# A decoder layer on eight cores: the causal mask moved into VectorE's maximum pass, the subtraction to GpSimd, and a new order of work

## The chip, the cores and the metric

The kernel runs on the 8 cores of one Trainium2 chip. Each core computes four of the 32 batches with the same program and other data; nothing passes between the cores. The metric is device microseconds of the slowest core, the median of several runs. The profile shows one execution, on its slowest core (core 1). Engines: PE is TensorE's matmul, PEld its weight load, DVE VectorE, ACT ScalarE, POOL GpSimd, SP the queue that issues the DMAs.

## The reference

One decoder layer on `x` (32 x 112 x 256) with a context of 32 x 375 x 256, all fp32, 16 heads of 16 channels:

```
q = x@Wq+bq ; lat = gelu(x@Wkd+bkd); lat = lat[..., :64]+lat[..., 64:]; k, v = split(lat@Wku+bku)
a = softmax(where(causal, q@k.T/4, -inf)) ; x = layernorm(x + (a@v)@Wo+bo)
q = x@Wq2+bq2 ; k, v = split(ctx@Wkv+bkv)
a = softmax(q@k.T/4 - slope_h*|key-query-(375-112)|) ; x = layernorm(x + (a@v)@Wo2+bo2)
p = softmax(x@router.T) ; two best of 8 experts, weights p/(sum+1e-6)
x = layernorm(x + sum_k w_k*(x@expert_k + p_k))
```

## The kernel before

A core takes its four batches b = 0..3 through three parts. **Self attention:** `latent`, `keys_self`, `queries_self`, `values_self` project a batch; `scores_self(b)` makes the scores of 16 heads as four strips r of four heads (each 112 x 448, one PSUM bank); the softmax makes `probs_s[r]`; `turned_self(b, r)` transposes it on PE, `take_self` copies the result out of PSUM, `weighted_self` multiplies by the values, and `out_self_turned`, `att_self`, `att_self_turned`, `out_self`, `residual_self`, `norm_self`, `x1_turned` finish the part. **Cross attention** does the same with 375 keys, in four quads j of four heads: `keys_cross`, `values_cross`, `queries_cross`, `scores_cross(b, j)`, `max_cross`, `exps_cross`, `turned_cross(b, j, c)` over three chunks c of keys, `take_cross`, `weighted_cross`, `out_cross`, `norm_cross`. **Experts:** `x2_turned` and `x2_rest` split x2 into two fp32r parts (high and rest); `router` makes the logits; `experts_pair(b, n)` multiplies with two experts of which the weights too are split (`weights(k)`: ACT makes the high part, POOL the rest), and DVE sums.

Of the kernel before, what the change touches and what calls it, by code (L numbers as in the profile page):

```python
# [18 lines left out]
LATENT2 = 128  # L19
# [21 lines left out]
    ("atr_s", 0): 1, ("atr_s", 1): 1, ("atr_s", 2): 1, ("atr_s", 3): 1, ("atr_x", 0): 7, ("atr_x", 1): 2,  # L41
    ("atr_x", 2): 3, ("atr_x", 3): 1, ("ks", 0): 0, ("ks", 1): 3, ("ks", 2): 2, ("ks", 3): 2, ("kx", 0, 0): 6,
    ("kx", 0, 1): 3, ("kx", 1, 0): 5, ("kx", 1, 1): 3, ("kx", 2, 0): 4, ("kx", 2, 1): 1, ("kx", 3, 0): 1,
    ("kx", 3, 1): 4, ("lat", 0): 1, ("lat", 1): 2, ("lat", 2): 2, ("lat", 3): 0, ("logits", 0): 0,
    ("logits", 1): 4, ("logits", 2): 2, ("logits", 3): 2, ("moe", 0, 0): 7, ("moe", 0, 1): 1, ("moe", 0, 2): 2,
# [1175 lines left out]
```

## Time and profile before

| | |
|---|---|
| median of 3 runs | 166.46 us (164.88 to 169.21) |
| the profiled execution | 165.81 us; span of its slowest core 164.0 us |
| PE busy | 150.1 us (92%) |
| PEld busy | 108.4 us (66%) |
| DVE busy | 107.1 us (65%) |
| ACT busy | 100.3 us (61%) |
| POOL busy | 31.4 us (19%) |

The span runs from the first to the last instruction of a core; the profiled execution's own time is 1.8 us above it. The busy shares are means over stages that differ: loads and the first projections until about 18 us, self attention mixed with the first cross scores until about 66, cross attention with the first experts until 142, the last experts and the last norm behind that.

### The profile page before, as it was taken

To read this page: it belongs to the slowest core of one execution; us is meant where nothing else is said; L and a number is where in the kernel's file an instruction comes from. 1 tells how busy PE (TensorE), PEld (TensorE's weight loads), DVE (VectorE), ACT (ScalarE), POOL (GpSimd) and SP (SyncE) were. 2 spreads that over 40 slices of the span, in tenths; PEclk is the share of its full clock that TensorE was granted. 3 is DMA by queue.
4 is the path that set the end of the run, shared out by engine and by line. 5 is a ranking of instruction groups with operands and counts; after the bars stand their busy time and mean duration, and the time that the engine had idled before them with its cause. 6 is when DMAs were issued, how large, how long until landed. Compare 5 with 4: busy or idle time off the path is not lost.

```text
span 164.0 us, 4075 instructions; the slowest of 8 cores (159.6 to 164.0 us)
## 1 busy us (share of the span) xinstructions
PE 150.1 (92%) x1456; PEld 108.4 (66%) x1456; DVE 107.1 (65%) x348; ACT 100.3 (61%) x225; POOL 31.4 (19%) x50
## 2 busy tenths in 40 slices
PE   6669989999998989999999999999999999889940
PEld 2457767688867667677656667787666676667720
DVE  1021832887868887496686576758866684678892
ACT  3030486773879799899868499297678876410100
POOL 8000101102018602640010004011102010131311
PEclk9965999999999999999999999999999999999998
DMA  3799999600290080000000000000100000010000
GB/s 98 171 288 220 242 228 226 151 4 0 43 335 7 9 326 22 0 0 4 2 0 4 0 2 4 0 4 0 30 0 4 0 4 0 0 32 4 25 5 28
DMA packets 4660, 10.34 MB, mean 63 GB/s; under 512 B 512, under 2 KB 2672, under 8 KB 4640
## 3 DMA queue, kind: packets, MB, share of 16 engines
q1 hardware_dynamic: 4640, 10.08, 22.9%
q8 instruction: 12, 0.20, 0.5%
q14 instruction: 8, 0.07, 0.1%
HBM read 9.62 MB, written 0.46 MB: 61 GB/s over the span
## 4 chain that ended last, share of the span: by engine, by line
PE 76%; DMA 9%; ACT 5%; issue 4%; DVE 2%; SPq 2%; POOL 1%; POOLq 0%; ACTq 0%; DVEq 0%
PE bank L361 19%; PE bank L517 13%; PE bank L368 11%; PE bank L530 8%; PE bank L507 7%; DMA w_stage<-in_w_staged_dram 5%; DMA columns_sb<-in_columns_dram 4%; PE bank L437 3%; PE bank L349 2%; PE bank L355 2%; PE bank L427 2%; PE bank L423 2%; PE bank L404 2%; PE bank L448 2%; PE bank L558 2%
## 5 line engine op out<-in xcount | busy, mean ns | idle before, releaser
L918 DVE CUSTOM_DVE_ANT_0 lowered_x<-bank,alibi_sb 112x375 f32<-112x375 f32 x64 | 31.5, 545 | 8.2 <-PE bank L507 7.6
L731 ACT ACTIVATE probs_x<-lowered_x,nmax_x 112x375 f32<-112x375 f32 x64 | 35.1, 601 | 0.9 <-DVE nmax_x L918 0.9
L646 ACT ACTIVATE probsT_x<-bank 128x448 f32<-128x448 f32 (+1 forms) x42 | 22.4, 542 | 13.4 <-PE bank L517 13.0
L517 PE MATMUL bank<-columns_sb,probs_x 112*128 112x112 f32 (+1 forms) x192 | 27.9, 270 | 0.9 <-ACT probsT_x L646 0.4
L517 PEld LDWEIGHTS bank<-columns_sb,probs_x 112*128 112x128 f32 (+1 forms) x192 | 21.6, 156 | 8.6 <-issue 5.4
L1096 POOL TENSOR_TENSOR rstd<-veps,minus_half 112x1 f32<-112x1 f32 x12 | 6.7, 561 | 54.9 <-DVE veps L886 54.9
L530 PE MATMUL bank<-probsT_x,v_x 128*32 128x112 f32 (+1 forms) x384 | 15.1, 266 | 0.0
L507 PE MATMUL bank<-k_x,q_x 32*112 32x375 f32 x128 | 14.4, 519 | 0.1
L368 PE MATMUL bank<-wexp_hi,x2T_lo 128*112 128x512 f32 x32 | 13.6, 425 | 0.0
L850 DVE TENSOR_REDUCE nmax_s<-bank 112x4 f32<-112x448 f32 x16 | 9.1, 617 | 6.6 <-PE bank L427 6.6
L1005 DVE SCALAR_TENSOR_TENSOR acc<-bank,coefficients,acc 112x256 f32<-112x256 f32 x20 | 8.8, 479 | 6.1 <-PE bank L368 5.8
L368 PE MATMUL bank<-wexp_lo,x2T_hi 128*112 128x512 f32 x32 | 12.6, 394 | 0.0
L368 PE MATMUL bank<-wexp_hi,x2T_hi 128*112 128x512 f32 x32 | 12.5, 391 | 0.0
L361 PE MATMUL bank<-xwkv,ctxT 128*128 128x256 f32 (+1 forms) x48 | 12.4, 381 | 0.0
L530 PEld LDWEIGHTS bank<-probsT_x,v_x 128*32 128x32 f32 (+1 forms) x384 | 8.3, 109 | 5.5 <-issue 1.4
L361 PE MATMUL bank<-ctxT,xwkv 128*128 128x375 f32 x32 | 11.6, 485 | 0.0
L1090 POOL TENSOR_TENSOR wexp_lo<-w_stage,wexp_hi 128x1024 fp32r<-128x1024 f32 x4 | 9.5, 2372 | 5.0 <-ACT wexp_hi L643 4.9
L361 PEld LDWEIGHTS bank<-xT,w_first_sb 128*128 128x128 f32 x48 | 7.9, 240 | 2.6 <-DMA w_first_sb<-in_w_first_dram 1.9
L437 PE MATMUL bank<-columns_sb,probs_s 112*112 112x112 f32 x64 | 8.8, 265 | 0.8 <-ACT probs_s L682 0.8
L361 PE MATMUL bank<-xT,w_first_sb 128*128 128x112 f32 x48 | 8.3, 326 | 1.0 <-DMA w_first_sb<-in_w_first_dram 0.8
L859 DVE TENSOR_TENSOR probs_s<-bank,nmax_s 112x448 f32<-112x448 f32 x16 | 9.2, 615 | 0.0
L1112 POOL TENSOR_TENSOR x_in<-x_in,bias_rows_sb 112x256 f32<-112x256 f32 x4 | 2.9, 726 | 31.5 <-DMA x_in<-in_x_dram 31.5
(107 smaller groups left out, 250.6 us busy)
## 6 DMA issues: line engine op xcount, KB each, us to landing
alibi_sb<-in_alibi_dram SPq DMA_DIRECT2D x4, 656.2 KB, 17.4
w_stage<-in_w_staged_dram SPq DMA_DIRECT2D x4, 512.0 KB, 5.6
ctxT<-in_ctx_turned_dram SPq DMA_DIRECT2D x4, 375.0 KB, 5.8
w_outs_sb<-in_w_outs_dram SPq DMA_DIRECT2D x1, 768.0 KB, 9.0
xwkv<-in_w_kv_dram SPq DMA_DIRECT2D x1, 512.0 KB, 7.5
xT<-in_x_turned_dram SPq DMA_DIRECT2D x4, 112.0 KB, 6.6
...
```

The lines of the kernel that those rows point to most:

```text
L361: mm = pe.matmul(dst, lhsT(g), rhs(g), start=(g == 0), stop=(g == HALF - 1))
L368: mm = pe.matmul(dst, lhsT(l, g), rhs(r, g), start=(g == 0 and l == 1), stop=(g == HALF - 1 and l + r == 0))
L437: mm = pe.transpose(dst[0:T, j * T:(j + 1) * T], probs_s[r][:, j * T:(j + 1) * T], eye_f[0:T, 0:T])
L507: pe.matmul(dst[r][0:T, 0:KEYS], q_x[b % 2][row:row + STRIP, head, m, :], k_x[b % 2][row:row + STRIP, m, :], start=True, stop=True)\
L517: mm = pe.transpose(dst[0:kn, r * T:(r + 1) * T], probs_x[quad % 2][:, r, k0:k0 + kn], eye_f[0:T, 0:T])
L530: mm = pe.matmul(held["ot", b][row:row + STRIP, j * T:(j + 1) * T], v_x[b % 2][0:kn, c, m * HEADS // 2 + 2 * r + head, :], probsT_x[quad % ...
L646: return nc.scalar.activation(dst, src, ACT.Copy)
L731: nc.scalar.activation(probs_x[quad % 2][:, r, :], lowered_x[quad % 2][:, r, :], ACT.Exp, bias=nmax_x[:, quad % 2, r:r + 1], scale=-1.0).t ...
L850: nc.vector.tensor_reduce(nmax_s[:, r * QUADS:(r + 1) * QUADS], src, AX_X, ALU.max, negate=True).then_inc(s["nmax_s_sb"], 1)
L859: nc.vector.tensor_tensor(probs_s[r][:].rearrange("p (h k) -> p h k", k=T), src, nmax, ALU.add)\
L918: nc.vector.tensor_tensor_reduce(out=lowered_x[quad % 2][:, r, :], in0=held["sx", b, j, r][0:T, 0:KEYS], in1=alibi_sb[:, STRIPS * j + r, : ...
L1090: nc.gpsimd.tensor_tensor(weights_parts(1, k), w_stage[k % 2][:], weights_parts(0, k).bitcast(F32), ALU.subtract).then_inc(s["weights_lo"], 1)
```

## The change

- The mask is loaded in fp32 (112 x 112), and PE's 16 mask matmuls go. `max_self` becomes four fused DVE instructions a strip (one a head, 112 x 112): each reads the scores from PSUM, adds the mask, scales by -1/4, writes `probs_s[r]` and gives the minimum. `lower_self` moves to POOL and subtracts the minimum from `probs_s[r]` in SBUF, the minimum repeated along the keys; ACT takes the exponential with scale -1. The scores' bank is free after `max_self`.
- `latent`, `queries_self`, `keys_self` work on two batches p at once, 224 columns; `xT` is loaded in pairs. `values_self` and `scores_self` stay by batch.
- The router's weights are split into two fp32r parts by POOL once; a batch takes four fp32r matmuls of 16 and 8 columns, and DVE adds the two halves of the result.
- The weights of `latent` move into `columns`, which is now the first load.
- The order tables of all engines, the banks and the strings of the copies are new: 7 of 16 self copies (before 4) and 16 of 48 cross copies (before 6) are DVE's.

Three places of the order. SP's first loads, before and with the change:

```order
L269 DMA w_first_sb<-in_w_first_dram 128x2x256
L279 DMA xT<-in_x_turned_dram 128x224
L269 DMA w_first_sb<-in_w_first_dram 128x2x128
L269 DMA columns_sb<-in_columns_dram 128x171
L269 DMA wku<-in_w_keys_dram 128x512
L279 DMA xT<-in_x_turned_dram 128x224
L269 DMA causal_b<-in_causal_dram 112x448
L315 DMA ctxT<-in_ctx_turned_dram 128x750
L269 DMA xwkv<-in_w_kv_dram 128x1024
```

```order
L270 DMA columns_sb<-in_columns_dram 128x427
L280 DMA xT<-in_x_turned_dram 128x448
L270 DMA wku<-in_w_keys_dram 128x512
L270 DMA wq<-in_w_queries_dram 128x512
L270 DMA causal_sb<-in_causal_dram 112x112
L313 DMA ctxT<-in_ctx_turned_dram 128x750
L270 DMA xwkv<-in_w_kv_dram 128x1024
```

The constants that ACT's first step needs came fourth and come first; Wq came first and comes fourth; both tables have put the same batches' data on the way by `xwkv`.

The first softmax on DVE before, and then POOL's table from its first softmax step on with the change (L1102 is `lower_self`, L1108 adds the first bias to a loaded `x_in`, L1085 is a norm's power, L1112 adds the second bias to x1, L1079 the rest of the expert weights):

```order
L830 SCALAR_TENSOR_TENSOR q_s<-bank,columns_sb 128x224 x4
L850 TENSOR_REDUCE nmax_s<-bank 112x4 x4
L859 TENSOR_TENSOR probs_s<-bank,nmax_s 112x448 x4
L830 SCALAR_TENSOR_TENSOR q_s<-bank,columns_sb 128x224 x2
L865 COPY probsT_s<-bank 112x448
```

```order
L1102 TENSOR_TENSOR probs_s<-probs_s,nmax_s 112x448 x4
L1108 TENSOR_TENSOR x_in<-x_in,bias_rows_sb 112x256 x2
L1102 TENSOR_TENSOR probs_s<-probs_s,nmax_s 112x448 x4
L1108 TENSOR_TENSOR x_in<-x_in,bias_rows_sb 112x256
L1085 TENSOR_TENSOR rstd<-veps,minus_half 112x1
L1112 TENSOR_TENSOR x_in<-x,bias_rows_sb 112x256
L1102 TENSOR_TENSOR probs_s<-probs_s,nmax_s 112x448 x3
L1108 TENSOR_TENSOR x_in<-x_in,bias_rows_sb 112x256
L1102 TENSOR_TENSOR probs_s<-probs_s,nmax_s 112x448
L1079 TENSOR_TENSOR wexp_lo<-w_stage,wexp_hi 128x2x512 x2
L1085 TENSOR_TENSOR rstd<-veps,minus_half 112x1
```

The subtraction stood on DVE behind all four maxima; it now stands on POOL, in one queue with the biases (which wait for loads), the norms and the expert weights.

ACT in the middle, from the third batch's exponentials on, before and with the change (`probs_s` and `probs_x` are the exponentials, `wexp_hi` the high part of staged expert weights):

```order
L682 ACTIVATE probs_s<-probs_s 112x448 x4
L654 ACTIVATE attT_s<-bank,columns_sb 128x112 x2
L646 ACTIVATE v_x<-bank 128x16x16
L646 ACTIVATE probsT_s<-bank 112x448
L731 ACTIVATE probs_x<-lowered_x,nmax_x 112x375 x2
L646 ACTIVATE probsT_s<-bank 112x448
L643 ACTIVATE wexp_hi<-w_stage 128x2x512
L731 ACTIVATE probs_x<-lowered_x,nmax_x 112x375 x2
L643 ACTIVATE wexp_hi<-w_stage 128x2x512
```

```order
L677 ACTIVATE probs_s<-probs_s 112x448 x2
L642 ACTIVATE probsT_s<-bank 112x448
L677 ACTIVATE probs_s<-probs_s 112x448
L639 ACTIVATE wexp_hi<-w_stage 128x2x512
L642 ACTIVATE v_x<-bank 128x16x16
L642 ACTIVATE probsT_s<-bank 112x448
L650 ACTIVATE attT_s<-bank,columns_sb 128x112 x2
L639 ACTIVATE wexp_hi<-w_stage 128x2x512
L642 ACTIVATE v_s<-bank 112x16x16
L726 ACTIVATE probs_x<-lowered_x,nmax_x 112x375 x8
L677 ACTIVATE probs_s<-probs_s 112x448
```

The first two pieces of expert weights, which stood among the first cross exponentials, now stand ahead of them all.

The diff, cut to its core (the order tables, banks and shapes are left out):

```diff
-TAKEN_SELF = "vaaaavaavvaaaaaa"
-TAKEN_CROSS = "aaaaavavvaaaaaaaaavaavvaaaaaaaaaaaaaaaaaaaaaaaaa"
+TAKEN_SELF = "vaavavaaavavavva"
+TAKEN_CROSS = "vavvvaaaavvavvvaaaaaaaaaaaaaaaavavavvaavaavvaaaa"
...
+            def latent(p):
+                if p == 0:
+                    awaited(pe, "columns")
+                pe.wait_ge(xT_loaded[p], 16)
+                contracted(take(("lat", p), s["lat_sb"], p + 1)[:, 0:2 * T], lambda g: wkd[:, g, :],
+                           lambda g: xT[p][:, g, :]).then_inc(s["lat_mm"], 1)
...
-                for r in range(STRIPS):
-                    pe.matmul(dst[r][0:T, 0:QCOLS], eye_b[0:T, 0:T], causal_b[:], start=True, stop=False)
...
+                    pe.matmul(dst[0:T, 0:2 * EXPERTS], x2T[b % 2][0][:, g, :], rw_parts[:, g, :],
+                              start=(g == 0), stop=False)
+                    mm = pe.matmul(dst[0:T, 0:EXPERTS], x2T[b % 2][1][:, g, :], rw_parts[:, g, 0:EXPERTS],
+                                   start=False, stop=(g == HALF - 1))
...
+                for j in range(QUADS):
+                    last = nc.vector.tensor_tensor_reduce(
+                        out=probs_s[r][:, j * T:(j + 1) * T], in0=held["ss", b, r][0:T, j * T:(j + 1) * T],
+                        in1=causal_sb[:], scale=-SCALE, scalar=TOP, op0=ALU.add, op1=ALU.min,
+                        accum_out=nmax_s[:, r * QUADS + j:r * QUADS + j + 1])
+                last.then_inc(s["nmax_s_sb"], 1)
...
+            def lower_self(b, r):
+                n = b * STRIPS + r
+                pool.wait_ge(s["nmax_s_sb"], n + 1)
+                lowered = probs_s[r][:].rearrange("p (h k) -> p h k", k=T)
+                least = nmax_s[:, r * QUADS:(r + 1) * QUADS].unsqueeze(2).broadcast_to([T, QUADS, T])
+                nc.gpsimd.tensor_tensor(lowered, lowered, least, ALU.subtract).then_inc(s["lowered_s_sb"], 1)
```

## Rows read from the trace of the kernel before

**Rows 1.** Windows of core 1: length, busy by engine (instructions), granted clock, DMA.
```profile
5.00:10.00 5.00, 2.23 (x13) 1.91 (x13) 0.95 (x3) 0.35 (x1) 0.00 (x0) 0.91 0.89 239
10.00:15.00 5.00, 5.00 (x21) 4.48 (x22) 0.65 (x2) 1.34 (x4) 0.00 (x0) 0.50 0.97 277
17.76:36.00 18.24, 17.43 (x163) 13.46 (x162) 11.57 (x24) 13.38 (x31) 2.18 (x3) 1.00 0.77 178
36.00:66.00 30.00, 29.04 (x371) 21.46 (x369) 23.75 (x67) 23.40 (x50) 9.21 (x9) 1.00 0.30 102
66.00:142.00 76.00, 76.00 (x782) 53.33 (x778) 52.45 (x194) 57.36 (x126) 11.14 (x18) 1.00 0.01 3
142.00:164.00 22.00, 14.18 (x74) 10.44 (x68) 16.26 (x59) 2.73 (x12) 4.97 (x12) 0.97 0.06 18
```
**Rows 2.** The timeline of PE, first projection to first cross keys; the last matmul.
```profile
4.71 1.58 PE L361 MATMUL bank<-xT,w_first_sb 128*128 128x112 f32 x8 [0.16 <-DMA xT<-in_x_turned_dram]
7.12 0.70 PE L361 MATMUL bank<-xT,w_first_sb 128*128 128x112 f32 x4 [0.83 <-DMA w_first_sb<-in_w_first_dram]
9.76 1.17 PE L404 MATMUL bank<-latT,wku 128*128 128x112 f32 x4 [1.93 <-DVE q_s L830]
14.10 1.70 PE L423 MATMUL bank<-causal_b,eye_b 112*112 112x448 bf16 x4
15.73 1.13 PE L427 MATMUL bank<-k_s,q_s 32*112 32x112 f32 x32
17.76 1.43 PE L361 MATMUL bank<-ctxT,xwkv 128*128 128x375 f32 x4
...
157.32 0.39 PE L368 MATMUL bank<-wexp_hi,x2T_hi 128*112 128x512 f32 x1
```
**Rows 3.** The chain that ended last, in order of time: start, us, what.
```profile
2.62 6.02 DMA columns_sb<-in_columns_dram
21.32 0.46 PE bank L404 x4
24.35 2.00 PE bank L437 x16
26.34 0.76 PE bank L423 x4
28.08 0.90 PE bank L448 x32
29.62 1.28 PE bank L361 x4
79.83 0.88 PE bank L361 x4
91.42 0.88 PE bank L558 x8
146.93 2.76 PE bank L368 x12
```
**Rows 4.** The timeline of DVE, ACT and POOL around the softmaxes.
```profile
8.81 0.80 DVE L830 SCALAR_TENSOR_TENSOR q_s<-bank,columns_sb 128x224 f32<-128x224 f32 x2
19.02 2.21 DVE L859 TENSOR_TENSOR probs_s<-bank,nmax_s 112x448 f32<-112x448 f32 x4
24.50 0.73 POOL L1112 TENSOR_TENSOR x_in<-x_in,bias_rows_sb 112x256 f32<-112x256 f32 x1 [4.51 <-DMA x_in<-in_x_dram]
46.50 0.55 DVE L918 CUSTOM_DVE_ANT_0 lowered_x<-bank,alibi_sb 112x375 f32<-112x375 f32 x1
46.97 0.55 DVE L918 CUSTOM_DVE_ANT_0 lowered_x<-bank,alibi_sb 112x375 f32<-112x375 f32 x1
```
**Rows 5.** Groups by line: busy us, mean ns of one, idle before and its releaser.
```profile
L731 ACT ACTIVATE probs_x<-lowered_x,nmax_x 112x375 f32<-112x375 f32 x64 | 35.1, 601 | 0.9 <-DVE nmax_x L918 0.9
L1090 POOL TENSOR_TENSOR wexp_lo<-w_stage,wexp_hi 128x1024 fp32r<-128x1024 f32 x4 | 9.5, 2372 | 5.0 <-ACT wexp_hi L643 4.9
L643 ACT ACTIVATE wexp_hi<-w_stage 128x1024 fp32r<-128x1024 f32 x4 | 4.2, 1054 | 0.5 <-DMA w_stage<-in_w_staged_dram 0.5
```

More of the change, by code:

```diff
@@ L40 @@
 BANKS = {
[L41 to L45, printed above, removed]
@@ L83 @@
-    ("x1T", 1): 3, ("x1T", 2): 0, ("x1T", 3): 0, ("x2T", 0): 2, ("x2T", 1): 4, ("x2T", 2): 6, ("x2T", 3): 2,
-}
-TAKEN_SELF = "vaaaavaavvaaaaaa"
-TAKEN_CROSS = "aaaaavavvaaaaaaaaavaavvaaaaaaaaaaaaaaaaaaaaaaaaa"
-CONSTANTS = ("columns", "latent", "queries", "keys", "causal", "kv", "outs", "bias_rows", "alibi0", "alibi1", "alibi2",
+    ("atr_s", 0): 1, ("atr_s", 1): 2, ("atr_s", 2): 3, ("atr_s", 3): 1, ("atr_x", 0): 0, ("atr_x", 1): 2,
+    ("atr_x", 2): 0, ("atr_x", 3): 1, ("ks", 0): 0, ("ks", 1): 0, ("kx", 0, 0): 4, ("kx", 0, 1): 1,
@@ L91 @@
+TAKEN_CROSS = "vavvvaaaavvavvvaaaaaaaaaaaaaaaavavavvaavaavvaaaa"
+CONSTANTS = ("columns", "queries", "keys", "causal", "kv", "outs", "bias_rows", "alibi0", "alibi1", "alibi2",
              "alibi3")
 COLUMNS = {"eye": P, "bkd": 1, "bq": 2 * HALF, "bk": HALF, "bv": HALF, "xbq": 2 * HALF, "xbk": HALF, "xbv": HALF,
-           "router": HALF * EXPERTS, "iota": EXPERTS, "own": 2}
-def decoder_kernel(nc, x, x_turned, ctx_turned, columns, w_first, w_keys, w_outs, w_kv, bias_rows, w_staged, causal, alibi,
+           "router": HALF * EXPERTS, "iota": EXPERTS, "own": 2, "latent": HALF * LATENT2}
@@ L571, in _ @@
             for step, *at in (
-                (queries_self, 0), (latent, 0), (keys_self, 0), (values_self, 0), (latent, 1), (queries_self, 1),
-                (scores_self, 0), (keys_self, 1), (values_self, 1), (keys_cross, 0, 0), (latent, 2),
-                (keys_cross, 0, 1), (latent, 3), (keys_self, 2), (queries_self, 2), (values_cross, 0, 0),
-                (turned_self, 0, 0), (turned_self, 0, 1), (turned_self, 0, 2), (turned_self, 0, 3),
-                (scores_self, 1), (weighted_self, 0), (keys_self, 3), (keys_cross, 1, 0), (out_self_turned, 0),
@@ L577, in _ @@
-                (turned_self, 1, 0), (keys_cross, 1, 1), (turned_self, 1, 1), (att_self_turned, 0),
-                (queries_self, 3), (turned_self, 1, 2), (out_self, 0), (turned_self, 1, 3), (scores_self, 2),
-                (weighted_self, 1), (values_self, 2), (values_cross, 0, 1), (out_self_turned, 1),
-                (values_cross, 0, 2), (x1_turned, 0), (values_self, 3), (values_cross, 1, 0), (queries_cross, 0),
-                (turned_self, 2, 0), (att_self_turned, 1), (turned_self, 2, 1), (scores_cross, 0, 0),
@@ L587, in _ @@
-                (queries_cross, 1), (turned_self, 3, 2), (out_self, 2), (scores_cross, 0, 2),
-                (turned_cross, 0, 1, 0), (turned_self, 3, 3), (turned_cross, 0, 1, 1), (weighted_cross, 0, 1, 0),
-                (turned_cross, 0, 1, 2), (weighted_self, 3), (weighted_cross, 0, 1, 1), (scores_cross, 0, 3),
-                (weighted_cross, 0, 1, 2), (x1_turned, 2), (keys_cross, 2, 0), (turned_cross, 0, 2, 0),
-                (keys_cross, 2, 1), (turned_cross, 0, 2, 1), (scores_cross, 1, 0), (turned_cross, 0, 2, 2),
@@ new lines, in _ @@
+                (turned_self, 0, 0), (values_cross, 0, 0), (turned_self, 0, 1), (queries_self, 1),
+                (turned_self, 0, 2), (keys_cross, 1, 0), (turned_self, 0, 3), (scores_self, 1), (weighted_self, 0),
+                (keys_cross, 1, 1), (out_self_turned, 0), (values_cross, 0, 1), (turned_self, 1, 0),
+                (att_self_turned, 0), (values_cross, 0, 2), (turned_self, 1, 1), (out_self, 0),
+                (turned_self, 1, 2), (values_self, 2), (turned_self, 1, 3), (scores_self, 2), (weighted_self, 1),
@@ new lines, in _ @@
+                (weighted_cross, 0, 0, 1), (turned_cross, 0, 1, 0), (weighted_self, 2), (scores_self, 3),
+                (turned_cross, 0, 1, 1), (out_self_turned, 2), (weighted_cross, 0, 0, 2),
+                (weighted_cross, 0, 1, 0), (turned_cross, 0, 1, 2), (queries_cross, 1), (att_self_turned, 2),
+                (turned_cross, 0, 2, 0), (turned_self, 3, 0), (turned_cross, 0, 2, 1), (out_self, 2),
+                (turned_cross, 0, 2, 2), (scores_cross, 0, 3), (keys_cross, 2, 0), (turned_self, 3, 1),
@@ new lines, in _ @@
+                (weighted_cross, 0, 1, 1), (weighted_cross, 0, 1, 2), (turned_self, 3, 2), (keys_cross, 2, 1),
+                (turned_cross, 0, 3, 0), (x1_turned, 2), (turned_self, 3, 3), (turned_cross, 0, 3, 1),
+                (queries_cross, 2), (turned_cross, 0, 3, 2), (weighted_self, 3), (scores_cross, 1, 0),
+                (out_self_turned, 3), (weighted_cross, 0, 2, 0), (weighted_cross, 0, 2, 1),
+                (weighted_cross, 0, 2, 2), (weighted_cross, 0, 3, 0), (weighted_cross, 0, 3, 1),
@@ L631, in _ @@
+                (experts_pair, 3, 3),
             ):
```

450 lines of the change are left out of this document (219 added, 231 removed), and 63 rows, old and new, of the table BANKS.

## The prediction

> **What bounds the kernel now.** I read the busy shares by stretch first, then the first 18 us in order of time, then the chain of waits, then the groups by line for prices. From 66 to 142 us TensorE (PE) is busy in all of 76 us, VectorE (DVE) in 69% and ScalarE (ACT) in 75% [rows 1]: there only less matmul work shortens anything. From 17.76 to 66 it idles 0.81 + 0.96 us [rows 1]. Behind 142 it idles 7.82 of 22 us [rows 1]; its last matmul ends at 157.7 [rows 2], so 1.5 of that lie between the last products and 6.3 are the closing sums, the norm and the store. The start is different. PE waits for loads and for `columns`, which lands only 6.02 us after its issue at 2.62 [rows 3]; it then runs from 9.76 on without a pause, but at a granted clock of 0.50 of 2.4 GHz, the lower of the two levels, after having been busy 2.23 of the 5 us before [rows 1, 2]. So the first cross keys start only at 17.76 [rows 2].
>
> **The start.** Both orders do the same work ahead of `keys_cross(0, 0)`: the projections of batches 0 and 1, the values of both, the scores of batch 0. Before, 368 KB had landed at 4.71 and Wku, with 837 KB issued up to it, at about 9.7 [rows 2]. Now 437 KB are needed first; the 69 KB more at 239 GB/s [rows 1] put `latent(0)` at 5.0. Wku is done at 693 KB, Wq at 949 KB: from 5.0 at 239 GB/s that gives 6.1 and 7.1 us; between the landings seen before (496 KB at 7.12, 837 KB at 9.7, then 239 GB/s) it gives 8.6 and 10.2. I take the middle, 7.3 and 8.6. Then eight query records of 224 columns at 0.19 us (1.5, to 10.1), two DVE passes of 448 columns (0.80 for 224 and some 0.5 more [rows 4], to 11.4) over which the values run, the scores (1.1 [rows 2], to 12.5). The context and its weights had landed by about 12.6 (issued at 5.1, after 1.93 MB; now 1.89 MB). At the full clock `keys_cross(0, 0)` starts at 12.6, 5.2 us earlier. With a half-clock stretch over queries, values and scores it starts up to 3 us later; no row says which, since the work differs. I take 13.5, **4.3 us gained**; ends 2.0 and 5.2.
>
> **Matmuls that go.** Batches 1 to 3 still have four mask matmuls each at the full clock, 0.76 us [rows 3]: **2.3 us**; batch 0's (1.70) are in the start. The projections of batches 2 and 3 become 16 records fewer: a 112-column record takes 0.115 (0.46 for four), a 256-column one 0.22, so 224 columns 0.19 [rows 3]: 32 x 0.115 - 16 x 0.19 = **0.7, with the pauses between pieces 0.8**. The router takes 0.88 us for eight records [rows 3]; now four. No row has a narrow fp32r matmul. Below, it costs what these eight do, 0.11 each, 0.44 a batch; above, what a 512-column fp32r one does, 0.23 (2.76 for twelve [rows 3]), 0.92 a batch. At 8 and 16 columns the first is nearer; taking a little above it, 0.53 a batch, **1.4 us** over four; ends 1.8 and -0.2. Its reduction on DVE in place of a copy of 8 columns I cost at nothing.
>
> **The strip's softmax.** Before, a strip cost DVE two passes of 448 columns of 0.55 us [rows 4]. The fused instruction goes by start to start: 0.47 at 375 columns [rows 4]. At DVE's rate (0.47 for 375, 0.55 for 448) 112 columns come to 0.20, 0.8 a strip. If the read of the minimum stops overlapping, it is 0.35 and 1.4 a strip. I take 0.8, as the same instruction gives it. POOL's subtraction: 256 columns take 0.73 [rows 4], 1024 take 2.37 [rows 5], so 448 take 1.14. No row has the operand repeated along the keys; its ends are DVE's own 0.55 and the 2.37 of the long one. The first exponential can start 1.9 us after the scores (before 2.8), the fourth 5.4 (before 4.4). From the scores' end to the fourth exponential's end that makes 5.9 us. Under it PE has, behind `scores_self(1)`: `weighted_self(0)` 0.90, cross keys 1.28, four pieces of four transposes 0.50 each, three pieces of 256 columns 0.88 each, two smaller ones 0.7 together [rows 3]: 7.5 us. The bias that waits on POOL for a load ahead of batch 1's subtractions ended at 25.2 [rows 4]; by my start those scores end near 24, the first fused strip near 24.8, so it takes 0.4 of the cover. 1.2 us are left, 0.3 a strip: POOL may cost up to 1.45 before PE waits. The Trainium skill, GPSIMD Engine Reference, section Engine selection, says that elementwise work on a tile belongs on VectorE, GpSimd being about twice as slow with two inputs. By it the strip would take about 1.1, an estimate close to the one from rows, so price and sum stay; its advice against such a move is weighed in a rival below.
>
> **The crowded stretch.** From `scores_self(2)` to `turned_cross(0, 3, 2)` the new table gives PE 31.6 us of work. In 36 to 66 DVE was busy 23.75 and ACT 23.40 of 30 us [rows 1]; the new order puts the cross exponentials of batch 0, all four expert weights (1.05 each on ACT, 2.37 on POOL [rows 5]) and more copies by DVE (a pass of 448 columns each) into it: by count DVE 28 and ACT 29 us. So queues decide. Walking the four tables with these prices PE stops at `turned_cross(0, 0, 0)` for 1.5 us, since ACT first takes `weights(0)` and `weights(1)` and then four exponentials of 0.55 (35.1 for 64 [rows 5]); at `turned_self(2, 3)` for 0.4; at `queries_cross(1)` for 0.4, behind `weights(3)`: **2.3 us, where 0.96 was idle**. The self stage ahead of it I give 0.5 (before 0.81); the cross stage, where PE never stopped and DVE now does ten copies more, 1.0 (before 0).
>
> **The end.** The four expert pairs of batch 1 move behind the last weighted product: 4 x 1.38 us on PE [rows 3], which leave the cross stage. DVE's sums move with them; by its table the last norm comes 25.3 us behind that product, against 25.1 if the four pairs were simply added to what ran there before: **0.2 lost.**
>
> **The sum,** against the profiled execution's own 165.8 us (span 164.0; the median of the runs shown is 166.46, 0.4% above): 165.8 - 4.3 - 2.3 - 0.8 - 1.4 + (1.3 - 0.3 + 1.0 + 0.2) = **159.2 us**.
>
> **Rivals.**
> - *Given back in the middle (162 to 168).* DVE and ACT at about 90% in one stretch, in fixed order, lose more than my walk shows, or the fused pass costs 1.4 a strip (eight strips in that stretch, 4.8 us more on DVE). For it: 29 of 31.6 us on ACT leave little room. Against: before, at 79% and 78% of the stretch [rows 1], PE idled only 0.96 of 30 us. Stops of 7 to 10 us where I have 3.8 give 162.4 to 165.4, with the start's lower end 167.7.
> - *Slower: POOL's subtraction on the path (169 and above).* Should the repeated operand raise it to the upper end, 2.3 us, each batch's four strips exceed the cover by 4 x (2.3 - 1.45) = 3.4 us, 13.6 over four batches, of which the last two batches hide a part behind cross work: about 10, 169 us. It decides from about 2.1 us a strip on, where the whole gain is gone. The Trainium skill's advice, read strictly, would put all 16 x 0.59 us of the slower engine onto the path: 168.6. For the rival: POOL is one queue with loads, norms and weights in it. Against: POOL's two durations lie on a line [rows 4, 5].
> - *Better (153 to 157).* The loads come at 239 GB/s, no half-clock stretch, and no stops: 165.8 - 5.2 - 4.5 - 1.5 = 154.6.
> - *The start does not move.* If Wq lands last and the clock halves, only 2 us come of it: 161.5, inside the range.
>
> **Chances.** The forecast, 157 to 162: 0.56. Better: 0.18. Given back: 0.18, of which a quarter still is under 163.1. POOL on the path: 0.08. About 2% is what a measurement of this kernel can tell from no change; 2% off 166.46 are 163.1 and 169.8. So faster 0.78, within 0.14, slower 0.08. The range that leaves out 2 in 10 is 155.0 to 164.5.
>
> **What would show it.** `keys_cross(0, 0)` on PE near 13.5 us; no mask matmul; router 0.5 a batch; fused passes 0.2 apart; POOL's subtraction near 1.1 and the fourth exponential of a strip group under 6.5 us behind the scores; ACT's `weights(0)` and `weights(1)` ahead of a PE gap of about 1.5 us at the first `turned_cross`; PE's idle time between there and the end of the cross stage under 5 us. I am wrong if POOL's subtraction is above 1.5 us, if the start is not before 15.8, or if PE idles over 7 us in the middle.

## The result and the profile after

The changed kernel takes **156.51 us** (median of 4 runs, 156.24 to 158.55), the kernel before, beside it, 166.19 (164.88 to 169.21): ratio 0.947, 95% interval 0.938 to 0.957. In a second series it took 157.05 (6 runs), ratio 0.949 (0.944 to 0.954). The forecast was 159.2, in 155.0 to 164.5. The profiled execution took 158.55, its slowest core (6) 156.4. In some executions a die shows a lower granted clock and the time is some per cent longer; ratios, and the table's times from c1 on, are of the other executions alone (e9 had two, b1 one and hence no ratio), while the profiles of e6 and b1 are of such longer ones.

The page of the changed kernel, slowest core: busy time, share and instructions of each engine, then the shares of the chain that ended last.

```profile
PE 144.0 (92%) x1392; PEld 104.4 (67%) x1392; DVE 108.6 (69%) x452; ACT 92.2 (59%) x206; POOL 46.5 (30%) x68
PE 78%; issue 9%; ACT 4%; DMA 3%; DVE 2%; POOL 2%; POOLq 0%; SPq 0%; DVEq 0%; ACTq 0%
```

PE is 6.1 us less busy than before, at the same share; of POOL's 15.1 us more, 14.6 are the subtractions. The stretches from the first cross keys on, core 6 (columns as in [rows 1]):

```profile
15.38:36.00 20.62, 20.21 (x204) 15.83 (x204) 11.89 (x77) 13.28 (x28) 9.90 (x12) 0.97 0.70 172
36.00:60.00 24.00, 22.06 (x262) 16.88 (x254) 20.22 (x109) 19.60 (x41) 18.71 (x16) 1.00 0.35 102
60.00:126.00 66.00, 66.00 (x708) 46.15 (x700) 53.30 (x193) 50.39 (x114) 8.48 (x17) 1.00 0.01 4
```

PE idles 0.41, 1.94 and 0.00 us: it is the bound in nearly all of this. The crowded stretch did not jam, at 84% on DVE, 82% on ACT and 78% on POOL, and the cross stage lost nothing although DVE's share rose from 69 to 81%. (Of the 1.94, 0.72 is a gap at 53 us for which the profile names no releaser; in the second series six of the eight cores idle 1.2 there, almost all of it one stop of 1.17.)

The new prices, in the timelines of the same core (start, length of the group, engine, line, operation, count, idle time before and who ended it): two fused passes of DVE, POOL's subtractions, a router.

```profile
15.75 0.27 DVE L846 CUSTOM_DVE_ANT_0 probs_s<-bank,causal_sb 112x112 f32<-112x112 f32 x1
15.95 0.27 DVE L846 CUSTOM_DVE_ANT_0 probs_s<-bank,causal_sb 112x112 f32<-112x112 f32 x1
16.50 3.60 POOL L1102 TENSOR_TENSOR probs_s<-probs_s,nmax_s 112x448 f32<-112x448 f32 x4 [11.54 <-DVE nmax_s L846]
128.13 0.24 PE L553 MATMUL bank<-rw_parts,x2T_hi 128*112 128x16 f32 x1
128.23 0.24 PE L555 MATMUL bank<-rw_parts,x2T_lo 128*112 128x8 f32 x1
128.33 0.24 PE L553 MATMUL bank<-rw_parts,x2T_hi 128*112 128x16 f32 x1
128.43 0.24 PE L555 MATMUL bank<-rw_parts,x2T_lo 128*112 128x8 f32 x1
128.53 0.65 PE L511 MATMUL bank<-columns_sb,probs_x 112*119 112x112 f32 x4
```

Read from start to start: a fused pass 0.20 us (forecast 0.20), a subtraction 0.90 (1.14), a router 0.40 (0.53).

The start differs from core to core. PE on core 6, then on core 2:

```profile
1.38 3.17 PE L374 MATMUL bank<-x1T 128*128 128x448 bf16 x8 [1.38 <-DVE x1T L810]
5.31 1.83 PE L358 MATMUL bank<-xT,columns_sb 128*128 128x224 f32 x4 [0.76 <-DMA xT<-in_x_turned_dram]
7.84 1.83 PE L402 MATMUL bank<-latT,wku 128*128 128x224 f32 x4 [0.69 <-ACT latT L658]
9.46 3.19 PE L358 MATMUL bank<-xT,wq 128*128 128x224 f32 x8
15.38 1.53 PE L358 MATMUL bank<-ctxT,xwkv 128*128 128x375 f32 x4
...
4.71 0.99 PE L358 MATMUL bank<-xT,columns_sb 128*128 128x224 f32 x4 [0.24 <-DMA xT<-in_x_turned_dram]
6.40 0.99 PE L402 MATMUL bank<-latT,wku 128*128 128x224 f32 x4 [0.69 <-DMA wku<-in_w_keys_dram]
7.61 1.78 PE L358 MATMUL bank<-xT,wq 128*128 128x224 f32 x8 [0.21 <-DMA wq<-in_w_queries_dram]
11.97 1.53 PE L358 MATMUL bank<-ctxT,xwkv 128*128 128x375 f32 x4
```

The same four records take 1.83 us on one core and 0.99 on the other. That is nearly the factor of two between the lower level (1.2 GHz) and 2.4, and I read it so from the durations alone: the column of the granted clock reads 1.00 on both. Core 2 waits for its loads and still has the cross keys 3.4 us earlier.

All kernels side by side, from PE's timeline of each of the eight cores in one profile. "Keys" is the start of `keys_cross(0, 0)`, mean and range; "middle" from there to the end of the last weighted product, least and mean of the cores; then on to the last matmul; from there to the span's end it is 6.3 us before and 6.05 in all others.

| kernel | keys | middle | last pairs | median us | before, beside it | ratio to before |
|---|---|---|---|---|---|---|
| before | 15.46 (13.23 to 17.76) | 124.19, 124.96 | 15.6 | 166.19 | | |
| changed | 13.68 (11.97 to 15.83) | 113.67, 114.66 | 19.9 | 156.51 | 166.19 | 0.947 (0.938 to 0.957) |
| c1 changed, again | 12.74 (12.01 to 15.52) | 113.68, 114.68 | 19.9 | 157.05 | 165.79 | 0.949 (0.944 to 0.954) |
| e1 masks back | 13.90 (12.94 to 15.06) | 116.10, 116.36 | 19.9 | 159.12 | 165.79 | 0.966 (0.959 to 0.972) |
| e2 router fp32 | 12.46 (11.63 to 13.89) | 114.83, 114.91 | 20.25 | 158.40 | 165.79 | 0.961 (0.956 to 0.967) |
| e3 subtraction on DVE | 12.51 (11.96 to 13.92) | 121.44, 122.13 | 19.9 | 165.50 | 165.79 | 0.999 (0.995 to 1.003) |
| e9 same, behind the four | 12.98 (11.93 to 14.22) | 122.87, 124.70 | 19.9 | 167.5 | 166.37 | 1.007 (0.998 to 1.015) |
| e4 POOL twice | 12.79 (12.09 to 14.21) | 120.14, 120.16 | 19.9 | 163.03 | 165.18 | 0.987 (0.983 to 0.991) |
| e5 projections apart | 13.01 (12.06 to 14.28) | 114.06, 114.59 | 19.9 | 157.95 | 165.18 | 0.957 (0.953 to 0.962) |
| e6 longer warm-up | 12.47 (12.07 to 12.81) | 113.69, 115.46 | 19.9 | 158.02 | 165.18 | 0.955 (0.948 to 0.963) |
| e7 queries first | 13.77 (12.68 to 15.29) | 113.69, 114.12 | 19.9 | 156.77 | 165.18 | 0.950 (0.942 to 0.957) |
| e8 weights later | 13.23 (12.09 to 15.36) | 114.28, 114.62 | 19.9 | 157.89 | 166.37 | 0.949 (0.944 to 0.953) |
| b1 e6 and e8 | 12.34 (12.13 to 12.52) | 114.60, 115.77 | 19.9 | 156.87 | 166.37 | none |
| e10 no warm-up | 14.26 (13.59 to 15.26) | 113.67, 114.26 | 19.9 | 158.49 | 166.37 | 0.952 (0.949 to 0.956) |

The least middle repeats within 0.02 us over five profiles (113.67 to 113.69), so it measures better than the median, which is that of the slowest of eight cores. The medians come from three series on different chips, in which the kernel before took 165.79, 165.18 and 166.37; so a median of e4 to e10 that differs from c1's by under about 1 us says little. Nor does one profile fix a start: seven profiles are of one and the same start (changed, c1, e2, e3, e4, e8, e9), and their means lie between 12.46 and 13.68. From before to changed the least middle falls by 10.5 us; 4.3 of that come back behind it, where batch 1's four expert pairs now stand.

### The profile page after: what moved, and what is told of

It reads as the page before. It is cut to its first block, busy times and chain, and to the rows that moved or that the text cites. A ratio compares the mean times of both kernels' runs of the same rounds, so it can differ in the third digit from the quotient of the medians.

```text
span 156.4 us, 4042 instructions; the slowest of 8 cores (151.9 to 156.4 us)
## 1 busy us (share of the span) xinstructions
PE 144.0 (92%) x1392; PEld 104.4 (67%) x1392; DVE 108.6 (69%) x452; ACT 92.2 (59%) x206; POOL 46.5 (30%) x68
## 4 chain that ended last, share of the span: by engine, by line
PE 78%; issue 9%; ACT 4%; DMA 3%; DVE 2%; POOL 2%; POOLq 0%; SPq 0%; DVEq 0%; ACTq 0%
PE bank L358 23%; PE bank L511 15%; PE bank L524 8%; PE bank L501 8%; PE bank L365 7%; PE bank L431 5%; PE bank L421 3%; DMA xT<-in_x_turned_dram 3%; PE bank L352 2%; PE bank L442 2%; PE bank L346 2%; ACT probs_x L726 1%; PE bank L402 1%; PE bank L410 1%; ACT L677 1%
## 5 line engine op out<-in xcount | busy, mean ns | idle before, releaser
L726 ACT ACTIVATE probs_x<-lowered_x,nmax_x 112x375 f32<-112x375 f32 x64 | 34.2, 601 | 1.8 <-DVE nmax_x L908 1.7
L511 PE MATMUL bank<-columns_sb,probs_x 112*128 112x112 f32 (+1 forms) x192 | 28.4, 271 | 1.2 <-ACT probs_x L726 1.2
L511 PEld LDWEIGHTS bank<-columns_sb,probs_x 112*128 112x128 f32 (+1 forms) x192 | 21.4, 155 | 10.3 <-issue 5.3
L1085 POOL TENSOR_TENSOR rstd<-veps,minus_half 112x1 f32<-112x1 f32 x12 | 7.1, 592 | 57.4 <-DVE veps L876 57.4
L642 ACT ACTIVATE probsT_x<-bank 128x448 f32<-128x448 f32 (+1 forms) x32 | 17.3, 542 | 10.7 <-PE bank L511 10.4
L1102 POOL TENSOR_TENSOR probs_s<-probs_s,nmax_s 112x448 f32<-112x448 f32 x16 | 14.6, 932 | 20.0 <-DVE nmax_s L846 19.9
L846 DVE CUSTOM_DVE_ANT_0 probs_s<-bank,causal_sb 112x112 f32<-112x112 f32 x64 | 13.0, 269 | 2.7 <-PE bank L421 2.7
L365 PE MATMUL bank<-wexp_hi,x2T_lo 128*112 128x512 f32 x32 | 13.6, 425 | 0.0
L365 PE MATMUL bank<-wexp_lo,x2T_hi 128*112 128x512 f32 x32 | 12.6, 395 | 0.0
L822 DVE SCALAR_TENSOR_TENSOR q_s<-bank,columns_sb 128x448 f32<-128x448 f32 x4 | 2.6, 679 | 14.2 <-PE bank L358 14.2
L918 DVE COPY probsT_x<-bank 128x448 f32<-128x448 f32 (+1 forms) x16 | 9.8, 623 | 3.3 <-PE bank L511 3.2
L1079 POOL TENSOR_TENSOR wexp_lo<-w_stage,wexp_hi 128x1024 fp32r<-128x1024 f32 x4 | 9.5, 2370 | 1.4 <-ACT wexp_hi L639 1.2
L431 PEld LDWEIGHTS bank<-columns_sb,probs_s 112*112 112x112 f32 x64 | 6.9, 135 | 3.3 <-issue 1.5
```

The costliest lines, as they stand in the source:

```text
L365: mm = pe.matmul(dst, lhsT(l, g), rhs(r, g), start=(g == 0 and l == 1), stop=(g == HALF - 1 and l + r == 0))
L431: mm = pe.transpose(dst[0:T, j * T:(j + 1) * T], probs_s[r][:, j * T:(j + 1) * T], eye_f[0:T, 0:T])
L511: mm = pe.transpose(dst[0:kn, r * T:(r + 1) * T], probs_x[quad % 2][:, r, k0:k0 + kn], eye_f[0:T, 0:T])
L642: return nc.scalar.activation(dst, src, ACT.Copy)
L726: nc.scalar.activation(probs_x[quad % 2][:, r, :], lowered_x[quad % 2][:, r, :], ACT.Exp, bias=nmax_x[:, quad % 2, r:r + 1], scale=-1.0).t ...
L846: last = nc.vector.tensor_tensor_reduce(out=probs_s[r][:, j * T:(j + 1) * T], in0=held["ss", b, r][0:T, j * T:(j + 1) * T], in1=causal_sb[ ...
```

## The experiments

**c1: the changed kernel again**

> The changed kernel itself, run beside the three below on the same chip, so that they can be compared with it and not only with the kernel before. Both theories: about 156.5 us, 0.94 to 0.96 of the kernel before. What is looked at besides is the spread of the first cross keys over the cores: if the early loads set it, every core has projections at the short duration (0.92 to 0.99 us for four records of 224 columns) and a wait for a load ahead of them; if the slow matmuls set it, cores differ by the number of groups that take 1.8 us.

157.05 us. Seven cores have the cross keys between 12.01 and 12.94, at 0.99 to 1.02 us for the key records; the eighth, whose latent, key and query records all ran at twice the time, at 15.52. So it is the slow matmuls that make the late start. A second thing spreads the cores: core 0, then core 4, with the granted clock in the column before the DMA share:

```profile
17.00:32.00 15.00, 14.48 (x148) 11.63 (x152) 8.22 (x43) 10.37 (x25) 6.26 (x9) 1.00 0.96 229
17.00:32.00 15.00, 15.00 (x126) 11.77 (x127) 7.03 (x39) 9.00 (x21) 5.66 (x7) 0.81 0.76 177
```

For these 15 us cores 4 and 5 are granted 0.81 and 0.82, neither of the two levels, while cores 6 and 7 of the same die show 1.00 throughout. Core 4 does 126 matmuls where core 0 does 148, and its middle takes 117.26 us, 3.6 more. Its keys were early (12.18), and it ends within 0.1 us of the core that started late (155.4 and 155.5).

**e1: the mask matmuls back.** `eye_b` is the bf16 identity, `zeros_b` a bf16 tile of zeros; adding zeros stands for the mask.

```
+ for r in range(STRIPS):
+     pe.matmul(dst[r][0:T, 0:QCOLS], eye_b[0:T, 0:T], zeros_b[:], start=True, stop=False)
```

> Four bf16 matmuls of 448 columns a batch are put ahead of the self scores again, adding zeros. Theory A, that TensorE's own work is the bound nearly everywhere: each batch's four cost what they cost in the kernel before, 0.76 us at the full clock, so 3.0 us over four batches, up to 4 where batch 0's run at twice the duration: 159.5 to 160.5. Rival B, that the self stage waits for the strips' softmax (DVE, GpSimd, ScalarE) and the masks were in its shadow: under 1.2 us, 156.5 to 157.7.

159.12 us, 2.1 more than c1: 0.4 below A's range and 1.4 above B's. The least middle grows by 2.42: start against start (core 3 against core 0 of c1), the scores of batches 1 to 3 come 0.76, 0.76 and 0.89 us later. Those of batch 0 come 0.90 later, the greater part of the 1.2 by which the mean of the keys moves. A's mechanism holds; the median shows less than the sum of both, as it is the slowest core's.

**e2: the router alone undone**

```
- pe.matmul(dst[0:T, 0:2 * EXPERTS], x2T[b % 2][0][:, g, :], rw_parts[:, g, :], ...
- mm = pe.matmul(dst[0:T, 0:EXPERTS], x2T[b % 2][1][:, g, :], rw_parts[:, g, 0:EXPERTS], ...
+ for t in (1, 0):
+     mm = pe.matmul(dst, x2T[b % 2][t][:, g, :].bitcast(F32), rw[:, g, :], ...
```

> The router alone is put back: eight fp32 matmuls of 8 columns, and a copy on DVE. Theory A: 0.88 us a batch in place of about 0.4, so 1.9 us over four batches less what the last batch's waits hide: 157.9 to 158.6. Rival B, that the router sits on a path that waits for DVE and ScalarE (second parts, exponentials, coefficients): 0.5 us or less.

158.40, 1.35 more than c1. In the trace 1.15 in the least middle (three routers) and 0.39 behind it (the last one): 1.54, or 0.385 for each of four. A.

**e3: the subtraction back on DVE**

```
- (lower_self, 0, 0), (lower_self, 0, 1),                                     # POOL's table
...
+ (max_self, 0, 0), (lower_self, 0, 0), (max_self, 0, 1), (lower_self, 0, 1),  # DVE's table
...
```

> The subtraction of the maximum goes back from GpSimd to VectorE, right behind the fused passes of its strip; all else as changed. VectorE gets 16 passes of 448 columns, 0.55 us each and 8.8 in all, GpSimd loses 14.6. Theory A, that neither engine bounds and TensorE sets the time: 0 to +1.0 us, with the first exponential of a strip group earlier and PE's stop of 0.4 at the first turned strip shorter. Rival B, that the gain of the change hangs on VectorE's relief in the stretch where it is busy 84% (36 to 60 us): its stops grow by the eight strips there, 8 x 0.55 = 4.4 us less the 3.8 us that it idles, and what queues behind them; +2 to +5 us, 158.5 to 161.5.

165.50: as slow as the kernel before, 8.5 us above c1, where B allowed 5. PE's stops of 0.47 us and more on core 5, behind the first cross keys (timeline, idle time in brackets):

```profile
16.55 1.00 PE L402 MATMUL bank<-latT,wku 128*128 128x224 f32 x4 [0.51 <-DVE nmax_s L846]
29.57 0.39 PE L346 MATMUL bank<-columns_sb,att_s 112*128 112x112 f32 x2 [0.72 <-DVE att_s L873]
38.77 1.13 PE L358 MATMUL bank<-xwkv,ctxT 128*128 128x256 f32 x4 [0.67 <-DVE nmax_s L846]
44.52 0.38 PE L346 MATMUL bank<-columns_sb,att_s 112*128 112x112 f32 x2 [2.01 <-DVE probsT_s L862]
49.07 0.57 PE L511 MATMUL bank<-columns_sb,probs_x 112*128 112x112 f32 x4 [1.17 <-DVE nmax_x L915]
62.86 1.50 PE L358 MATMUL bank<-ctxT,xwkv 128*128 128x375 f32 x4 [0.58 <-DVE nmax_s L846]
65.74 0.57 PE L431 MATMUL bank<-columns_sb,probs_s 112*112 112x112 f32 x4 [0.47 <-DVE nmax_x L915]
```

Every releaser is DVE. Two of the stops are projections and one is cross keys, none of which needs a softmax: they wait for a score bank that DVE empties late (now 1.44 us a strip, from 12.67 to 14.11 in its timeline). With the smaller ones, and what PE loses right behind a stop, they put PE's matmuls 7.5 us later by 68 us than on core 0 of c1, nearly all of the 7.8 by which the least middle grows.

**e9: the same, but the four subtractions behind the four fused passes**

```
+ (max_self, 0, 3), (lower_self, 0, 0), (lower_self, 0, 1), (lower_self, 0, 2), (lower_self, 0, 3),
...
```

> The subtraction on VectorE again, but all four of a batch behind its four fused passes, so that the score banks come free as early as in the changed kernel (there the passes were interleaved, 1.44 us a strip, and the kernel took 165.7). Theory A, that the loss of that run was VectorE's work itself, 16 x 0.66 us more in a stretch where it is full: most of it stays, 162.5 to 165. Rival B, that it was the place (banks held longer, matmuls waiting for banks): the stops named for the fused pass vanish, 2.5 to 4 us come back and it ends at 158.5 to 161.5.

167.5 (166.47 and 168.52): neither range holds it. The stops for banks are gone, as B had it, but longer ones come, on core 3 at the first transposed strip of batches 1 to 3 (three rows of PE, then ACT's wait behind the first of them):

```profile
29.27 0.60 PE L431 MATMUL bank<-columns_sb,probs_s 112*112 112x112 f32 x4 [1.86 <-ACT probs_s L677]
42.30 0.59 PE L431 MATMUL bank<-columns_sb,probs_s 112*112 112x112 f32 x4 [2.82 <-ACT probs_s L677]
63.09 0.60 PE L431 MATMUL bank<-columns_sb,probs_s 112*112 112x112 f32 x4 [3.02 <-ACT probs_s L677]
28.64 0.58 ACT L677 ACTIVATE probs_s<-probs_s 112x448 f32<-112x448 f32 x1 [3.38 <-DVE probs_s L857]
```

On DVE either the banks or the exponentials are late; on POOL neither is, since its subtractions run beside the next fused passes. With this planned order, where the subtraction runs decides over the whole gain. (Another order, planned for DVE, was not tried.)

**e4: POOL's subtraction twice**

```
+ nc.gpsimd.tensor_tensor(spare[n % 3][:].rearrange("p (h k) -> p h k", k=T), lowered, least, ALU.subtract)
  nc.gpsimd.tensor_tensor(lowered, lowered, least, ALU.subtract).then_inc(s["lowered_s_sb"], 1)
```

> GpSimd does each strip's subtraction twice, the first time into a spare tile: 1.8 us a strip in place of 0.90, with no other engine's work changed. The prediction's bound (A): a strip may cost GpSimd 1.45 us before TensorE waits, so behind the scores of batch 1 TensorE idles 4 x 0.35 = 1.4 us more, about as much for batch 0 and less for batches 2 and 3, which cross work hides: +1.5 to +4.5 us, 158.2 to 161.5. Rival B, that the cover is larger than the prediction's walk made it: under +1.0 us. Rival C, that GpSimd is a bound already and every strip's 0.9 us shows: +8 us or more.

163.03, 6.0 more than c1, and 6.46 in the least middle: above A's range and under C's. A's places are right for batches 0 and 1, its price isn't. PE on core 7, at the strips of batches 0, 1 and 3 (two more, for batch 2, of 0.30 each):

```profile
18.92 0.60 PE L432 MATMUL bank<-columns_sb,probs_s 112*112 112x112 f32 x4 [0.41 <-ACT probs_s L678]
20.83 0.57 PE L432 MATMUL bank<-columns_sb,probs_s 112*112 112x112 f32 x4 [0.43 <-ACT k_s L651]
23.96 0.57 PE L432 MATMUL bank<-columns_sb,probs_s 112*112 112x112 f32 x4 [1.03 <-ACT v_x L643]
33.20 0.57 PE L432 MATMUL bank<-columns_sb,probs_s 112*112 112x112 f32 x4 [0.91 <-ACT probsT_s L643]
35.97 0.59 PE L432 MATMUL bank<-columns_sb,probs_s 112*112 112x112 f32 x4 [0.37 <-ACT probs_s L678]
65.94 0.59 PE L432 MATMUL bank<-columns_sb,probs_s 112*112 112x112 f32 x4 [0.44 <-ACT probs_s L678]
```

Batch 1's two make 1.28 us, against the 1.4 worked out for it; the new gaps of all batches, with 0.36 at the cross keys behind, add to about 3.9. A stop costs more than its idle time says: start against start with c1 (core 0), the matmul behind the 1.03 comes 1.20 later, behind the 0.91 1.07, behind the 0.37 0.54. Counted so, the first two batches lose 1.4 and 1.7 us, and the rest of some 6.4 comes with batches 2 and 3, of which A had cross work hide a part.

**e5: projections of one batch each**

```
+ for k in range(2):
+     mm = contracted(dst[:, k * T:(k + 1) * T], lambda g: wkd[:, g, :], lambda g: xT[p][:, g, k * T:(k + 1) * T])
```

(and so for queries and keys)

> The latent, query and key projections are split into one matmul of 112 columns for each batch again (16 more records in all), everything else as changed. Theory A, that each record has its price where it stands: 0.4 us for the second pair and 0.4 to 0.8 for the first, whose matmuls run at either duration: +0.8 to +1.2, 157.4 to 158.2. Rival B, that waits for loads and for the exponentials of batch 0 hide them: under +0.4.

157.95, 0.9 more than c1 and, against the kernel before in each series, 1.5 more: A by the first count. The least middle grows by 0.38, as A said for the second pair; the first pair's share (0.27 in the mean of the keys) is within the spread of starts.

**e6 and e10: the warm-up**

```
WARM_UPS = 8      # e6: 10, with 4 more behind latent(0) and 3 behind values_self(1);  e10: 0
```

> TensorE is kept busy through its pauses at the start: ten warm-up matmuls where eight stood, four more behind the latent projection and three behind the values of batch 1. Theory A, that the early projections take twice their time (1.83 us for four records) because TensorE paused for loads and for ScalarE just before: on every core the projections now run at 0.92 to 1.00 us for four records and the queries at 1.7 for eight, the first cross keys start at 12.0 to 12.6 on all eight cores, and the time, which the slowest core sets, falls by 0.5 to 2 us: 154.5 to 156. Rival B, that the loads set the start: keys and queries wait for Wku and Wq as before, and seven more matmuls add 0 to 1 us: 156.5 to 157.5.

> The eight warm-up matmuls are left out. Theory A, that the pace of the early projections depends on what TensorE did just before: all eight cores run latent, keys and queries at 1.83 us for four records, as the slowest cores of the changed kernel did, and the first cross keys start at 15.2 to 16 us on each (changed kernel: 12.0 to 15.8, mean 12.7 and 13.7 in two profiles). Since a core takes 139.6 us from there to its end where its clock is undisturbed, spans become 155 to 156 and the time 157.5 to 158.5, +0.5 to +1.5, the less because the slowest core often started late already. Rival B, that the clock at the start does not follow the warm-up: starts spread as before, no change in time.

On the start A is right both ways for the key records. With the longer warm-up they take 0.92 to 1.02 on all cores, though the latent records ahead of them still take 0.92 to 1.70, and the cross keys start within 0.74 us of each other. Without any, PE comes out of 4.0 to 4.8 us of idling, latent and key records take 1.83 to 1.86 on every core, and the eight queries 2.28 to 3.19 where A had 3.66: the pace rises within them, earlier than A had it. Core 5 of e6, then core 6 of e10:

```profile
5.09 1.21 PE L358 MATMUL bank<-xT,columns_sb 128*128 128x224 f32 x4
6.13 0.92 PE L374 MATMUL bank<-x1T 128*128 128x448 bf16 x4
6.99 1.00 PE L402 MATMUL bank<-latT,wku 128*128 128x224 f32 x4
7.82 1.68 PE L358 MATMUL bank<-xT,wq 128*128 128x224 f32 x8
...
4.80 1.83 PE L358 MATMUL bank<-xT,columns_sb 128*128 128x224 f32 x4 [4.80 <-DMA xT<-in_x_turned_dram]
7.36 1.86 PE L402 MATMUL bank<-latT,wku 128*128 128x224 f32 x4 [0.72 <-DMA wku<-in_w_keys_dram]
9.01 3.19 PE L358 MATMUL bank<-xT,wq 128*128 128x224 f32 x8
```

On the time e10 lies in A's range (158.49), though the keys start at 13.6 to 15.3 and not at 15.2 and later. That it is slower than c1 isn't shown: it is 1.4 more by the medians, 0.9 against the kernel before in each series, and the intervals of the ratios overlap. e6, with 158.02, gains nothing. In its profile all four cores of a die were granted 0.81 from about 17 to 32 us. Whether starting all cores early brings that on, or it was chance, these runs don't settle.

**e7: first loads and first projections in the order of before**

```
- (load_columns,), (load_xT, 0), (load_keys,), (load_queries,), ...
+ (load_queries,), (load_xT, 0), (load_columns,), (load_keys,), ...
- (latent, 0), (keys_self, 0), (queries_self, 0), ...
+ (queries_self, 0), (latent, 0), (keys_self, 0), ...
```

> The first loads and the first projections are put back into the order of before: query weights first, then the turned inputs, then the constants with the latent weights, then Wku; TensorE starts with the queries, then latent and keys. The rest is as changed, so a pair of batches is still projected at once. Theory A, the prediction's, that the new first loads bring the start: columns land later by the 256 KB ahead of them, the latent projection and with it keys and values start 1.0 to 1.5 us later, and the first cross keys at 13.7 to 14.2 in place of 12.6 on most cores: +1.0 to +1.5 us. Rival B, that what counts is the sum of bytes up to the last of them, the same in both, and that the query passes on VectorE (0.74 us of wait now) then lie under the latent work: 0 to -0.7 us.

The cross keys come 1.0 us later in the mean, at 13.77, in A's range and just above the seven means of the other start. The time is 156.77, 0.3 less than c1: what the first load moves at the start isn't seen at the end of the slowest core. By its interval 1 us more would not be excluded.

**e8: the expert weights out of the crowded stretch; b1: e8 and e6 together**

```
- (weights, 0) ... (weights, 3)    # ACT: among exps_self(2) to exps_cross(0, 2)
+ (weights, 0) ... (weights, 3)    # ACT: behind take_self(3, 3), out_self(3), exps_cross(1, 1, 3), exps_cross(1, 2, 3)
```

> The splitting of the four expert weights moves out of the stretch of 40 to 58 us: on ScalarE and GpSimd it now comes between 66 and 84 us, ahead of the first use at about 90; nothing else changes. Theory A, the prediction's cause of the stop at the first turned cross strip (ScalarE takes weights(0) and weights(1), 1.05 us each, ahead of the exponentials that TensorE waits for): the stop of 1.17 us, seen on all eight cores of the changed kernel, falls to 0.2 or less, and from the first cross keys to the last weighted product undisturbed cores take about 112.6 us in place of 113.7: -0.8 to -1.2 us. Rival B, that VectorE's fused passes of the same strips are as late as ScalarE (the trace names VectorE as the releaser on some cores): the stop stays above 0.8, gain under 0.4. Rival C, that the weights open a new stop in the cross stage or come too late for the first expert: 0 to +2 us.

> The longer warm-up of the run above and the later weights together, as the version that should beat both kernels. If both theories hold: first cross keys at 12.0 to 12.8 us on all eight cores, 112.6 us from there to the last weighted product on the undisturbed ones, 154 to 156 us, 1 to 2 under the changed kernel. If the granted clock falls in 12 to 36 us on a die whenever TensorE is fed earlier, as it did on four cores with the longer warm-up (0.87 to 0.89 of 2.4 GHz there, 1.2 to 3.3 us lost), the start's gain is given back and it ends where the weights alone end.

157.89 for e8, at the same ratio as c1; b1's one execution in the table took 156.87. Neither is shown to be better than the changed kernel. The stop of 1.17 us stands, as B had it, and a new one of 0.55 opens in the cross stage, behind `weights(2)`: the least middle is 0.6 longer, as C had it. Core 2 of e8: PE, then ACT's first cross exponentials, then DVE.

```profile
42.98 0.57 PE L511 MATMUL bank<-columns_sb,probs_x 112*128 112x112 f32 x4 [1.17 <-DVE nmax_x L908]
71.76 0.58 PE L511 MATMUL bank<-columns_sb,probs_x 112*128 112x112 f32 x4 [0.55 <-ACT v_x L642]
...
40.44 2.09 ACT L726 ACTIVATE probs_x<-lowered_x,nmax_x 112x375 f32<-112x375 f32 x4
...
41.02 0.42 DVE L891 TENSOR_TENSOR y<-bank,x_in 112x256 f32<-112x256 f32 x1 [0.83 <-PE bank L358]
42.28 0.55 DVE L908 CUSTOM_DVE_ANT_0 lowered_x<-bank,alibi_sb 112x375 f32<-112x375 f32 x1
```

The four exponentials end at 42.53, 0.45 us before PE goes on, so they no longer hold it. What does is a bank: `turned_cross(0, 0, 0)` writes bank 5, from which the DVE pass at 42.28, `max_cross(0, 1, 0)`, still reads scores. On all eight cores of e8, of the changed kernel and of c1, PE goes on 0.70 us after the start of that pass. The pass stands in DVE's table behind `residual_self(1)` (41.02, with its moments), which waits for PE's own `out_self(1)`. In the changed kernel the fourth exponential ends 0.08 to 0.25 us before PE goes on, so there the two come almost together and the profile names now ACT, now DVE. Another bank for the strip, or the pass ahead of the residual, was not tried.

b1's keys start by 12.52 on all cores, but in its profile cores 4 to 7 were granted about 0.81 from 17 to 32 us, and four of the five middles above 116 us are theirs: the second case of its expectation.

## Why the prediction was right, and where it was not

The forecast was 2.7 us above the median, with the sign, the bound and the work right, and two terms mis-sized, in opposite directions. That it came as near is in part luck: from before to c1 the start gives 1.6 us less than forecast (2.7 for 4.3), and all that lies behind the first keys 4.0 more (6.3 for 2.3).

- **Matmuls that go:** right. Forecast behind the first keys 2.3 + 0.8 + 1.4 = 4.5; undone one at a time 2.4, 0.4 and 1.5, together 4.3 of the least middle and what follows. The projections were over-priced for the second pair (0.8 against 0.38; 32 x 0.115 - 16 x 0.19 is 0.64 already, not 0.7).
- **The start, 4.3 us:** over-sized. In the mean of the cores the first keys come 1.8 (first profile) to 2.7 us (c1) earlier. The step that failed is the place the term was read from: 17.76 [rows 2] is core 1's, the latest start of eight; the mean before was 15.46. On cores at full pace the forecast of 12.6 was good (12.0 to 12.9). The half-clock stretch it left open comes to single cores, which start at up to 15.8.
- **Stalls, +2.2 us with the end:** the wrong sign, and the larger error. Idle time of PE from the first keys on, core 6: 0.41 + 1.94 + 0.00 and some 0.5 behind 126 us, 2.85 in all; core 1 before 0.81 + 0.96 + 0 and 1.5 at its end [rows 1]. So about 0.4 came off where 2.2 was added (0.9, if core 7 before is set against core 0 of c1, both at the full clock). The 1.0 us for the cross stage was not there: DVE's ten further copies found room. Behind 126 us, with batch 1's experts between the last products and the last norms, PE idles 1.0 less than at the end before, where 0.2 more were forecast.
- **The named stops:** one of three is there, at its place, 1.17 us for 1.5. The cause that was given, ACT's weights and exponentials, is only one of two that come within 0.25 us of each other: e8 takes the weights away, and DVE's pass, which holds the bank, keeps the stop whole. The walk followed the exponentials and not the bank, so that the size was near is luck. The stops of 0.4 at `turned_self(2, 3)` and `queries_cross(1)` don't show.
- **The strip's softmax:** prices and cover were right for the kernel as it is (fourth exponential of batch 1 ends 6.3 us behind the scores; the limit given was 6.5). The cover's slack was about right where it was worked out, for batch 1 (1.7 us lost in e4 for 1.4), and too large in all: 0.9 us more a strip cost 6.5, as batches 2 and 3 hid less than was allowed for.
- **The rival on POOL** did not come about: 0.90 us a strip, far from its 2.1. What the prediction missed is the other side: left on DVE, where a pass takes 0.54 us from start to start (e3), the same subtraction costs the whole gain in both orders tried. The Trainium skill, GPSIMD Engine Reference, section Engine selection, puts elementwise work on VectorE, GpSimd being about twice as slow with two inputs. The ratio measured here, 0.90 to 0.54, is 1.7; the advice does not hold in this kernel: the slower engine is worth 8.5 us, since VectorE is the crowded one, and the measurement decides.

Where the gain lies, by means over the cores from before to c1: 2.7 in the start, 10.3 in the middle less 4.3 behind it, 0.3 at the end, 9.0 us. From the first keys to the last matmul, core 7 before (the full clock throughout) takes 139.8 us and core 0 of c1 133.5. Of these 6.3, taken from start to start without the waits, the masks are 2.55, the router 1.4 and the projections 0.4, close to what undoing them one at a time gives (2.4, 1.5, 0.4); waits are 0.9 less; and the matmuls that both kernels have take 1.0 less in the new order. What shortens those is open: no run undoes the order, the banks or the strings of the copies. In the start 0.9 is batch 0's masks (e1); what the first loads (1.0 in e7) and the first projections (0.3 in e5) gave there is not clear of the spread of 12.46 to 13.68.
